# Ten instead of eight slots for the edge matrices of a message-passing network

## The chip, the cores and the metric

The kernel is written for one core of a Trainium2 chip. It is one program with five instruction streams: TensorE (PE, with its weight loads as PEld), VectorE (DVE), ScalarE (ACT), GpSimd (POOL) and SyncE (SP), which issues most DMAs. Streams run in order and wait for each other on semaphores. The metric is the device time of one execution in microseconds; the time before is the median of three runs.

## What the kernel computes

Four graph networks run one after the other on the same graph (100,000 nodes of 32 features, 25,000 edges sorted by destination), each behind a layer norm and added to `x`. The change concerns the third one:

```python
h = out = relu(n_feat @ lin0_w.T + lin0_b)
eh  = relu(e_feat @ en1_w.T + en1_b)                       # 25,000 x 128
w_e = (eh @ en2_w.T + en2_b).reshape(-1, 32, 32)           # one 32x32 matrix for each edge
for _ in range(6):
    msg = einsum('ei,eio->eo', out[src], w_e)              # each edge's state by its own matrix
    agg = segment_sum(msg, dst) + conv_bias
    h = out = gru_cell(relu(agg), h)
```

All of `w_e` is 25,000 times 1,024 floats, some 100 MB. It is computed once and read in each of the six steps.

## The kernel before

**Tiling.** Edges lie in four quarters `t` of 6,272 columns; a tile of 128 partitions holds 32 features of each of the four quarters. The columns are cut into 14 blocks: one of 128 columns, one of 256, eleven of 512 and a last one of 256. In the text they are blocks 0 to 13. `net` in DRAM holds the edge matrices, 16 pieces for each block ("pairs" 0 to 15, `PAIRS`), each of 128 partitions by 1,024 floats in a full block: 512 KB.

**Stages.** Setup, then stage WE, which writes `net` with the weight tile `en2` (L1407 reads it), then the first two networks, then six message passes P5 to P10, then the rest. P5 is the first message pass; it also ends the second network (L2637 to L2649: it reads `x` and degrees for each block and stores `x`). P6 to P10 are the "GRU passes": each also does the GRU step of the pass before. The last GRU step and the fourth network follow.

**A block of a message pass.** PE copies the block's state into four PSUM banks (`copies4`, L1090). DVE then goes through the 16 pairs in `column_messages`: for each it waits for the load of that pair and multiplies it in place by the state (L2206). Behind pair 1 it makes the scan over the edges of the block before (L2137), and behind pairs 3, 8, 10, 11 and 13 pieces of the GRU step of the two halves (L2166, L2181, L2186, L2190). PE sums the products over partitions in four groups of four pairs (`edge_sums4`, L1101): group 0 is pairs 0 to 3, and so on. PE's order in a GRU pass is: transposes of the next block's gathered rows (L1039), the GRU's reset product (L1616, L1618), group 0, update and hidden products (L1622 to L1630), group 1, the same products for the other half, group 2, `copies4` of the next block, group 3. Each pair that PE has summed raises the semaphore `rd`, four in quick succession at the end of a group.

**Loads.** Pairs lie in slots. Pair number `n`, counted through all passes, goes to slot `n % WIDE`, and SP issues its load when `rd` says that pair `n - WIDE` has been summed:

```python
sp.wait_ge(sig["rd"][S_], q.n("rd", S_, i, k) + 1 - WIDE + CREDIT)
settle(sp)
sp.dma_start(ring[slot][:, 0:2 * wd(i)], net[n:n + 1, :, 0:2 * wd(i)] ...).then_inc(dma["ld_w"][slot], 16)
```

Six slots lie in the tile `ring`, two in `blocks4`. Since pairs come free four at a time, eight slots mean that the end of group `g` lets SP issue the four loads two groups further on. Before a pass, `first_matrices` issues the loads of its first `WIDE` pairs. In P5 SP also stores `x` of the next block ahead of pair 14's load (L634, waits for `xb`), and behind pair 15's load it reads `x` and degrees of the block after that (L624, L628; the first waits for the store to have landed).

**Between passes.** The scan's results go to a table in DRAM (L1724, L587), and POOL gathers rows of it for the next pass with 16 indirect DMAs for each full block (L887); these fill `gathered`, of which two buffers turn.

Of the kernel before, what the change touches and what calls it, by code (L numbers as in the profile page):

```python
# [22 lines left out]
P = 128  # L23
W = P
WB = 512
# [6 lines left out]
STEPS = 6  # L32
TILES = Q * T
BIG = 1 << 22
CREDIT = 8

ALU = mybir.AluOpType
ACT = mybir.ActivationFunctionType
# [40 lines left out]
LANES = 2  # L79
CHAINS = LANES * WB // W  # L80
RING = 6
WIDE = 8
CHUNKS = D * D // P
PAIRS = T * CHUNKS // 2
LEAD = PAIRS // 2
# [169 lines left out]
def gnn_kernel(nc, ins, out):  # L255
# [4 lines left out]
    EB = len(SIZES)  # L260
# [29 lines left out]
    with ExitStack() as ctx:  # L290
        def sb(name, shape, dt=F32):
            return ctx.enter_context(nc.sbuf_tensor(name, shape, dt))
# [3 lines left out]
        def sems(names, n=2):  # L296
            return {k: [ctx.enter_context(nc.semaphore(f"{k}{u}")) for u in range(n)] for k in names}
# [9 lines left out]
        dma = sems([k for k in LOADS + STORES if k not in SHARED and k not in ("ld_w", "st_we", "ld_n", "st_out", "st_tab", "ld_ea")])  # L307
# [1 line left out]
        dma["ld_ea"] = sems(["ld_ea"], 1)["ld_ea"]  # L309
        dma["ld_g0"] = sems(["ld_g0"], 4)["ld_g0"]  # L310
        dma.update(sems(["st_we"], RING))
        dma.update(sems(["ld_w"], WIDE))
        dma.update({k: dma[SHARED[k]] for k in ("st_tab4", "ld_x1")})
        dma.update(sems(["ld_n", "st_out"], LANES))
        s_const, s_idx, s_bd, s_start, s_slot, s_settled = one("s_const"), one("s_idx"), one("s_blockdiag"), one("s_start"), one("s_slot"), one("s_settled")
# [17 lines left out]
        blocks4 = sb("blocks4", [P, T, WB])  # L333
# [3 lines left out]
        tab_in, tab_out = w[3], [w[4][0], w[4][1], w[2][0], w[2][1]]  # L337
        ring_all = sb("ring", [P, RING * 2 * WB])
        ring = [ring_all[:, k * 2 * WB:(k + 1) * 2 * WB] for k in range(RING)]
        ring += [blocks4[:, 2 * k:2 * k + 2, :].rearrange("p c e -> p (c e)") for k in range(WIDE - RING)]  # L340

        picked = [[ring[k][:, c * WB:c * WB + WB] for k in (0, 1)] for c in (0, 1)]
        Z = [[ring[2][:, k * WB:k * WB + WB] for k in (0, 1)], [xb[k][:] for k in (0, 1)]]
# [4 lines left out]
        spread_bf = sb("spread_bf", [P, T, P], BF16)  # L348
        en1 = sb("en1", [D, P])
        en2 = sb("en2", [P, D * D])  # L350
        en2b = sb("en2b", [P, CHUNKS])
        rel_w = sb("rel_w", [P, 2, D * R])
        tv = sb("tv", [P, SLOT_TILES, T])
# [90 lines left out]
        def matrix_load(q, i, k):  # L444

            n = [p_[name] for name in MESSAGE_PASSES].index(q) * EB * PAIRS + i * PAIRS + k
            return n % WIDE, n // WIDE

        by_column = [(t, m) for m in range(PAIRS // T) for t in range(T)]

        def settle(eng):

            eng.sem_inc(s_settled, 1)

        def ready(eng, kind, u, n):

            eng.wait_ge(sig[kind][u], n + 1 + CREDIT)
            if eng is nc.sync or eng is nc.gpsimd:
                settle(eng)

        def spent(eng, kind, u, n, depth=1):

            eng.wait_ge(sig[kind][u], n + 1 - depth + CREDIT)
            if eng is nc.sync or eng is nc.gpsimd:
# [82 lines left out]
        def _(sp):  # L547

            for kind in SIGNALS:
                for u in (0, 1):  # L550
                    if kind not in SHARED and sig[kind][u]:
                        sp.sem_inc(sig[kind][u], CREDIT)

# [40 lines left out]
            def edge_matrices(q, i, k):  # L594

                t, m = by_column[k]
                n, (slot, _) = i * PAIRS + t * (PAIRS // T) + m, matrix_load(q, i, k)
                sp.wait_ge(sig["rd"][S_], q.n("rd", S_, i, k) + 1 - WIDE + CREDIT)
                settle(sp)
                sp.dma_start(ring[slot][:, 0:2 * wd(i)], net[n:n + 1, :, 0:2 * wd(i)].rearrange("a p f -> p (a f)")  # L600
                             ).then_inc(dma["ld_w"][slot], 16)

            def first_matrices(name):

                for k in range(WIDE):
                    edge_matrices(p_[name], 0, k)

            def gru_io(name):

                for i in range(EB):  # L610
                    for k in range(0 if i else WIDE, PAIRS):
                        edge_matrices(p_[name], i, k)

            def conv_io(name):
# [3 lines left out]
                def load(i):  # L618
                    for u in SPACES:
                        if i:  # L620
                            sp.wait_ge(sig["ln_c"][u], q.n("ln_c", u, i - 1) + 1 + CREDIT)
                            settle(sp)
                        stored(sp, "st_x", u, q.n("st_x", u, i))
                        sp.dma_start(fit(xb[u], i), x_sp[u, :, col(i)]).then_inc(dma["ld_x"][u], 16)  # L624
                        if i:
                            sp.wait_ge(sig["c1b"][u], q.n("c1b", u, i - 1) + 1 + CREDIT)
                            settle(sp)
# [405 lines left out]
        def _(pe):  # L1033
# [59 lines left out]
            def edge_sums4(q, i, m):  # L1093

                if m == 0:
                    pe.wait_ge(sig["scan"][S_], q.n("scan", S_, i) + CREDIT)
                pe.wait_ge(sig["pr"][S_], q.n("pr", S_, i, T * m + T - 1) + 1 + CREDIT)
                for c in (0, 1):
                    for t in range(T):
                        slot, _ = matrix_load(q, i, T * m + t)  # L1100
                        last = mm(message[t * D:t * D + D, 0:wd(i)], adders[2 * m + c], ring[slot][:, c * wd(i):(c + 1) * wd(i)],  # L1101
                                  start=(m == 0 and c == 0), stop=(m == PAIRS // T - 1 and c == 1))
                        if c == 1:
                            last.then_inc(sig["rd"][S_], 1)
# [984 lines left out]
        def _(dve):  # L2089
# [107 lines left out]
            def column_messages(q, i, between):  # L2197

                for k in range(PAIRS):
                    slot, turn = matrix_load(q, i, k)  # L2200
                    t = by_column[k][0]
                    dve.wait_ge(dma["ld_w"][slot], 16 * (turn + 1))
                    dve.wait_ge(sig["hrm"][S_], q.n("hrm", S_, i, t) + 1 + CREDIT)
                    pair = ring[slot][:, 0:2 * wd(i)].rearrange("p (c e) -> p c e", c=2)
                    state = fit(copied4[t], i).rearrange("p (a e) -> p a e", a=1).to_broadcast([P, 2, wd(i)])
                    v.tensor_tensor(pair, pair, state, ALU.mult).then_inc(sig["pr"][S_], 1)  # L2206
                    if k == 1 and i:
                        edge_scan(q, i - 1)
                    if k in between:
                        between[k]()  # L2210
                if i == EB - 1:
                    edge_scan(q, i)
# [603 lines left out]
```

## Time and profile before

| | |
|---|---|
| time, median of 3 runs | 7517.26 us (7503.6 to 7530.14) |
| profiled execution, first to last instruction | 7532.3 us |
| PE busy | 5555.1 us (74%) |
| DVE busy | 4513.6 us (60%) |
| POOL busy | 3534.7 us (47%) |
| ACT busy | 2474.8 us (33%) |
| message pass P5, first pair to last | 2613.9 to 3029.6 us |
| GRU passes P6 to P10, first pair to last | 3063.8 to 5022.4 us |

The shares are averages over stages with different limits. The message passes take about a third of the span, and there the order of the engines is another one: in a GRU pass of some 366 us DVE is busy for 306 us and PE for 289. Between two passes 33 us go by. Times in the views are counted from the first instruction of the profiled execution.

### The profile page before, as it was taken

Reading aid. Unit: us, or ns where it says so; the run is one execution under the profiler, and the core shown is the slowest. Engines: PE = TensorE matmul, PEld = TensorE weight load, DVE = VectorE, ACT = ScalarE, POOL = GpSimd, SP = SyncE. Lnnn points to the kernel's source line nnn. Section 1 sums busy time; section 2 is a strip of 40 time slices with the busy share of each in tenths; the row PEclk is TensorE's granted clock in tenths of the full one; section 3 lists DMA queues with packets and bytes.
Section 4 is the critical chain, followed back from the end, with each engine's and each line's share of the span. In section 5 each row is a group of like instructions: output and inputs, shape, how many; then the busy total and the mean of one; then the engine's idle time right before and its main releaser. Section 6 shows DMA issues by size and latency. Waiting matters only on the chain.

```text
span 7532.3 us, 70951 instructions
## 1 busy us (share of the span) xinstructions
PE 5555.1 (74%) x21045; PEld 2547.8 (34%) x21045; DVE 4513.6 (60%) x6673; ACT 2474.8 (33%) x4074; POOL 3534.7 (47%) x3814
## 2 busy tenths in 40 slices
PE   1896888444568766786868786866675787999998
PEld 0343444222223322323232323223454433444343
DVE  5465333123446578686869696863575545656666
ACT  1564333111223311211211121223321255666665
POOL 3777773667656453544535353636207566500000
PEclk9997888665558878898989898987797888999999
DMA  5001555232456588786868686861100001000000
GB/s 168 12 10 45 199 205 203 79 88 79 112 133 176 147 304 309 235 315 222 318 229 317 227 321 231 314 224 38 40 15 16 20 13 27 26 20 23 20 21 20
DMA packets 572066, 1039.69 MB, mean 138 GB/s; under 512 B 112302, under 2 KB 306499, under 8 KB 570788
## 3 DMA queue, kind: packets, MB, share of 16 engines
q1 hardware_dynamic: 458724, 976.22, 37.6%
q0 software_dynamic: 112960, 58.94, 4.7%
q8 instruction: 171, 2.80, 0.2%
q14 instruction: 211, 1.73, 0.1%
HBM read 828.11 MB, written 222.61 MB: 139 GB/s over the span
## 4 chain that ended last, share of the span: by engine, by line
PE 41%; POOL 14%; issue 13%; DVE 13%; DMA 12%; ACT 5%; SPq 1%; DVEq 0%; POOLq 0%; ACTq 0%
POOL gathered L887 11%; DMA ring<-net 6%; PE ps L1407 5%; PE ps L1101 4%; PE ps L1039 4%; PE ps L1189 3%; DVE ring L2206 2%; PE ps L1190 2%; PE ps L1194 2%; POOL edge_rows L1021 2%; PE ps L1162 2%; PE ps L1530 1%; PE ps L1171 1%; PE ps L1184 1%; DMA table<-w 1%
## 5 line engine op out<-in xcount | busy, mean ns | idle before, releaser
L887 POOL DMA_INDIRECT gathered<-table,idx_slot x2156 | 2090.3, 970 | 1067.9 <-issue 547.6
L2206 DVE TENSOR_TENSOR ring<-ring,ps 128x1024 f32<-128x1024 f32 (+2 forms) x1008 | 1064.3, 1080 | 319.5 <-DMA ring<-net 274.2
L1101 PE MATMUL ps<-ring,mats 128*32 128x512 f32 (+2 forms) x4032 | 669.9, 637 | 295.4 <-DVE ring L2206 228.8
L1039 PE MATMUL ps<-mats,gathered 128*128 128x128 f32 x1029 | 203.4, 337 | 590.7 <-DMA gathered<-table,idx_slot 550.2
L879 POOL COPY idx_slot<-idx_row 128x16 int32<-128x16 int32 (+2 forms) x154 | 31.9, 207 | 1111.1 <-SPq L592 1073.8
L2273 DVE SCALAR_TENSOR_TENSOR x_block<-ps,bias,blocks 128x512 f32<-128x512 f32 x300 | 224.4, 748 | 373.4 <-PE ps L1194 373.2
L1194 PE MATMUL ps<-ring,wts 128*128 128x512 f32 x600 | 345.8, 660 | 118.5 <-ACT blocks L1778 118.2
L1101 PEld LDWEIGHTS ps<-ring,mats 128*32 128x32 f32 x4032 | 152.7, 121 | 731.1 <-issue 549.7
L1039 PEld LDWEIGHTS ps<-mats,gathered 128*128 128x128 f32 x1029 | 135.4, 167 | 732.4 <-DMA gathered<-table,idx_slot 584.9
L1407 PE MATMUL ps<-w,en 128*128 128x512 f32 (+2 forms) x896 | 379.2, 583 | 0.0
L1189 PE MATMUL ps<-ring,wts 128*128 128x512 f32 x600 | 339.4, 649 | 41.0 <-ACT ring L1792 32.2
L2206 DVE TENSOR_TENSOR blocks<-blocks,ps 128x1024 f32<-128x1024 f32 (+2 forms) x336 | 351.5, 1080 | 25.6 <-DMA blocks<-net 24.4
L2489 DVE TENSOR_SCALAR ring<-ps,en2b 128x512 f32<-128x512 f32 (+2 forms) x224 | 153.2, 684 | 307.4 <-PE ps L1407 306.1
L2279 DVE TENSOR_TENSOR x_block<-ring,blocks 128x512 f32<-128x512 f32 x300 | 207.4, 691 | 200.6 <-ACT blocks L1785 200.5
L1785 ACT ACTIVATE blocks<-x_block,bias 128x512 f32<-128x512 f32 x300 | 217.0, 723 | 332.3 <-DVE x_block L2273 332.0
L1190 PE MATMUL ps<-ring,wts 128*128 128x512 f32 x600 | 324.3, 623 | 0.0
L1101 PE MATMUL ps<-blocks,mats 128*32 128x512 f32 (+2 forms) x1344 | 311.2, 588 | 0.0
L2137 DVE TENSOR_TENSOR_SCAN scan<-keep,scan,ps 128x512 f32<-128x512 bf16 (+1 forms) x126 | 144.1, 1144 | 266.1 <-PE ps L1437 237.8
L1039 PE MATMUL ps<-mats,w 128*128 128x128 f32 x687 | 162.3, 388 | 171.3 <-DVE w L2118 99.5
L2040 ACT ACTIVATE w<-ps,bias 128x512 f32<-128x512 f32 (+2 forms) x140 | 88.7, 634 | 574.1 <-PE ps L1634 574.1
L999 POOL DMA_INDIRECT gathered<-table,idx_slot x196 | 193.9, 989 | 143.3 <-PE ps L1039 78.3
L1407 PEld LDWEIGHTS ps<-w,en 128*128 128x128 f32 x896 | 176.2, 206 | 209.1 <-issue 186.6
(313 smaller groups left out, 11966.1 us busy)
## 6 DMA issues: line engine op xcount, KB each, us to landing
ring<-net SPq DMA_DIRECT2D x792, 512.0 KB, 4.3
blocks<-net SPq DMA_DIRECT2D x264, 512.0 KB
net<-ring SPq DMA_DIRECT2D x176, 512.0 KB, 2.8
gathered<-table,idx_slot POOLq DMA_INDIRECT x2352, 3.6
ring<-net SPq DMA_DIRECT2D x144, 256.0 KB, 3.2
table<-w SPq DMA_DIRECT2D x143, 256.0 KB, 2.7
ring<-d_sp SPq DMA_DIRECT2D x100, 256.0 KB, 4.2
x_sp<-x_block SPq DMA_DIRECT2D x79, 256.0 KB
```

What stands on the lines that cost most here:

```text
L887: pool.indirect_dma_start(dests(k), None, rows, bass.IndirectOffsetOnAxis(ap=dst[:, k:k + 1], axis=0)).then_inc(done, 16)
L999: pool.indirect_dma_start(G[t % 2][S_][:, k * P:k * P + P], None, table4.rearrange("r t f -> (r t) f"), bass.IndirectOffsetOnAxis(ap=slot[ ...
L1039: last = nc.tensor.transpose(dst[:, k * P:k * P + P], src[:, k * P:k * P + P], mat["ident"])
L1101: last = mm(message[t * D:t * D + D, 0:wd(i)], adders[2 * m + c], ring[slot][:, c * wd(i):(c + 1) * wd(i)], start=(m == 0 and c == 0), sto ...
L1189: mm(gate_a[c], wt["hr"], n_state[c], start=True, stop=True).then_inc(sig["gr"][c], 1)
L1190: mm(gate_b[c], wt["hz"], n_state[c], start=True, stop=True).then_inc(sig["gz"][c], 1)
L1194: mm(gate_a[c], wt["hn"], n_state[c], start=True, stop=True).then_inc(sig["ghn"][c], 1)
L1407: mm(fit((pB, pC)[k % 2][b], i), en2[:, c * P:c * P + P], fit(w[0][t % 2], i), start=True, stop=True).then_inc(sig["wep"][b], 1)
L1785: f(n_reset[c], n_change[c], ACT.Tanh, bias=one_col("nn")).then_inc(sig["n"][c], 1)
L2206: v.tensor_tensor(pair, pair, state, ALU.mult).then_inc(sig["pr"][S_], 1)
L2273: v.scalar_tensor_tensor(n_change[c], gate_a[c], one_col("hn"), n_reset[c], ALU.add, ALU.mult).then_inc(sig["rh"][c], 1)
L2279: v.tensor_tensor(n_change[c], n_state[c], n_reset[c], ALU.subtract).then_inc(sig["u1"][c], 1)
```

## The change

Two slots more: pair `n` goes to slot `n % 10`, and its load waits for pair `n - 10`. Slot 8 is the tile `en2`, which stage WE reads last; slot 9 is new memory, `ring_end`. Two completion semaphores of the new slots are those of WE's stores (`st_we`), so that their counts start higher (`loads_before`). `CREDIT` is the value that every semaphore gets at the start; it must not be under `WIDE`. No instruction is added or taken away on PE, DVE, ACT or POOL, and the loads stay 1,344.

```diff
-CREDIT = 8
+CREDIT = 10
...
-WIDE = 8
+WIDE = 10
+OWN_LOADS = 8
...
-        dma.update(sems(["ld_w"], WIDE))
+        dma.update(sems(["ld_w"], OWN_LOADS))
+        dma["ld_w"] = dma["ld_w"] + dma["st_we"][0:WIDE - OWN_LOADS]
+        loads_before = [0] * OWN_LOADS + [1 + len(range(n, EB * PAIRS, RING)) for n in range(WIDE - OWN_LOADS)]
...
-        ring += [blocks4[:, 2 * k:2 * k + 2, :].rearrange("p c e -> p (c e)") for k in range(WIDE - RING)]
+        ring += [blocks4[:, 2 * k:2 * k + 2, :].rearrange("p c e -> p (c e)") for k in range(OWN_LOADS - RING)]
...
+        ring += [en2[:], sb("ring_end", [P, 2 * WB])[:]]
...
-            return n % WIDE, n // WIDE
+            return n % WIDE, loads_before[n % WIDE] + n // WIDE
```

SP's queue in P5, from the first load of block 2 to the first of block 3, before. `ring` and `blocks` are slots, `x_sp` and `d_sp` are `x` and degrees in DRAM, brackets hold what a row waits for:

```order
L600 DMA ring<-net 128x1024 [waits rd0] x6
L600 DMA blocks<-net 128x1024 [waits rd0] x2
L600 DMA ring<-net 128x1024 [waits rd0] x6
L634 DMA x_sp<-x_block 128x512 [waits xb0]
L634 DMA x_sp<-x_block 128x512 [waits xb1]
L600 DMA blocks<-net 128x1024 [waits rd0] x2
L624 DMA x_block<-x_sp 128x512 [waits ln_c0,st_x0]
L628 DMA d_block<-d_sp 128x512 [waits q50]
L624 DMA x_block<-x_sp 128x512 [waits ln_c1,st_x1]
L628 DMA d_block<-d_sp 128x512 [waits q51]
L600 DMA ring<-net 128x1024 [waits rd0] x6
```

The same stretch of SP's queue after the change (`en` is slot 8, `ring_end` slot 9):

```order
L604 DMA ring<-net 128x1024 [waits rd0] x4
L604 DMA blocks<-net 128x1024 [waits rd0] x2
L604 DMA en<-net 128x1024 [waits rd0]
L604 DMA ring_end<-net 128x1024 [waits rd0]
L604 DMA ring<-net 128x1024 [waits rd0] x6
L638 DMA x_sp<-x_block 128x512 [waits xb0]
L638 DMA x_sp<-x_block 128x512 [waits xb1]
L604 DMA blocks<-net 128x1024 [waits rd0] x2
L628 DMA x_block<-x_sp 128x512 [waits ln_c0,st_x0]
L632 DMA d_block<-d_sp 128x512 [waits q50]
L628 DMA x_block<-x_sp 128x512 [waits ln_c1,st_x1]
L632 DMA d_block<-d_sp 128x512 [waits q51]
```

The stores still stand behind fourteen loads of the block, and the reads behind sixteen: nothing moves in the queue. What moves is the value of `rd` that each load waits for, two pairs lower.

SP's queue at the end of P6, with the first loads of P7 (128 columns wide, so 128x256) and the first table stores, before:

```order
L600 DMA ring<-net 128x512 [waits rd0] x6
L600 DMA blocks<-net 128x512 [waits rd0] x2
L600 DMA ring<-net 128x256 [waits rd0] x6
L600 DMA blocks<-net 128x256 [waits rd0] x2
L587 DMA table<-w 128x128 [waits q70]
```

The same place after the change:

```order
L604 DMA ring<-net 128x512 [waits rd0] x6
L604 DMA blocks<-net 128x512 [waits rd0] x2
L604 DMA en<-net 128x256 [waits rd0]
L604 DMA ring_end<-net 128x256 [waits rd0]
L604 DMA ring<-net 128x256 [waits rd0] x6
L604 DMA blocks<-net 128x256 [waits rd0] x2
L591 DMA table<-w 128x128 [waits q70]
```

Ten instead of eight loads of the next pass now stand ahead of the table's stores.

## Rows read from the trace of the kernel before

**Rows 1.** Waits, whole run: engine, line, waited for: us in total, times, longest.
```profile
DVE ring L2206 <- DMA ring<-net: 274.2, 171, 8.2
```

**Rows 2.** Timeline, DVE, P6: start, us, instruction, [idle before <- what ended it].
```profile
3191.83 1.22 DVE L2206 TENSOR_TENSOR ring<-ring,ps 128x1024 f32<-128x1024 f32 x1 [1.38 <-PE ps L1090]
3193.23 1.22 DVE L2206 TENSOR_TENSOR ring<-ring,ps 128x1024 f32<-128x1024 f32 x1 [0.17 <-DMA ring<-net]
...
3218.63 2.51 DVE L2206 TENSOR_TENSOR ring<-ring,ps 128x1024 f32<-128x1024 f32 x2 [1.75 <-DMA ring<-net]
```

**Rows 3.** Windows of 1 us: busy of each engine, PE clock, DMA share, GB/s.
```profile
2712.00:2713.00 1.00, 1.00 (x12) 0.25 (x8) 1.00 (x2) 0.07 (x1) 0.84 (x1) 0.83 1.05 425
3214.00:3215.00 1.00, 0.89 (x9) 0.30 (x2) 1.00 (x2) 0.00 (x0) 0.69 (x2) 1.00 0.09 33
3217.00:3218.00 1.00, 0.98 (x8) 0.33 (x8) 0.00 (x0) 0.00 (x0) 0.70 (x2) 1.00 1.03 397
```

**Rows 4.** Line L2206, P6 blocks 3 to 12: count, then idle before it, by releaser.
```profile
L2206 DVE TENSOR_TENSOR ring<-ring,ps x121: 690/1214/1223, 3136.2 to 3411.0; 128x1024 f32<-128x1024 f32 x120, 128x512 f32<-128x512 f32 x1
...
  DMA ring<-net: 16.2, 16
  PE ps L1090: 10.7, 6
```

**Rows 5.** The same idle time in P10, blocks 3 to 12 (4732 to 5006).
```profile
  DMA ring<-net: 18.5, 14
  PE ps L1090: 4.6, 3
```

**Rows 6.** Windows of blocks 3 to 12 in P5 and in P6, columns as Rows 3.
```profile
2697.10:3013.20 316.10, 202.20 (x1053) 73.03 (x1055) 260.84 (x371) 50.30 (x100) 127.14 (x136) 0.80 0.88 316
...
3136.20:3411.00 274.80, 226.19 (x1042) 75.56 (x1042) 246.58 (x251) 52.48 (x80) 129.22 (x139) 0.95 0.88 314
```

**Rows 7.** Timeline, P7 block 1: PE's transposes, SP's loads, DVE's pair 8.
```profile
3489.41 1.12 PE L1039 MATMUL ps<-mats,gathered 128*128 128x128 f32 x4 [7.78 <-DMA gathered<-table,idx_slot]
...
3495.22 5.42 SPq L600 DMA_DIRECT2D ring<-net  x6
...
3497.73 0.69 DVE L2206 TENSOR_TENSOR ring<-ring,ps 128x512 f32<-128x512 f32 x1 [7.31 <-DMA ring<-net]
```

**Rows 8.** Line L2206, P6: idle before it in blocks 0 and 1, 2, 13.
```profile
  DMA ring<-net: 17.7, 6
...
  DMA ring<-net: 4.1, 3
...
  DMA ring<-net: 3.7, 4
```

**Rows 9.** Line L2206, P5 blocks 3 to 12 (2697 to 3013): idle before it.
```profile
  DMA ring<-net: 38.2, 16
  DMA blocks<-net: 12.2, 14
```

**Rows 10.** Timeline, P5 block 3 into 4: SP's queue and DVE.
```profile
2706.46 8.51 SPq L600 DMA_DIRECT2D ring<-net  x6
2715.08 0.84 SPq L634 DMA_DIRECT2D x_sp<-x_block  x2
...
2721.01 0.32 SPq L624 DMA_DIRECT2D x_block<-x_sp  x1
...
2722.90 8.30 SPq L600 DMA_DIRECT2D ring<-net  x6
...
2729.94 1.22 DVE L2206 TENSOR_TENSOR ring<-ring,ps 128x1024 f32<-128x1024 f32 x1 [4.40 <-DMA ring<-net]
```

**Rows 11.** The chain that ended last, P6 block 2 and P7 block 1: start, us, what.
```profile
3106.44 6.07 DMA gathered<-table,idx_slot
...
3485.86 3.50 DMA gathered<-table,idx_slot
```

**Rows 12.** Line L887, P6 blocks 0 to 3: count, ns min/median/max.
```profile
L887 POOL DMA_INDIRECT gathered<-table,idx_slot x41: 940/944/1227, 3062.2 to 3114.7; - x41
```

## Prediction

> **What bounds the kernel now.** I read four views in this order: the table of waits, for who waits for a load of `net`; DVE's timeline in one GRU pass, for where in a block that happens; windows of one microsecond, for whether the DMA engines are full or idle at that time; and the line of the waiting instruction by stretch, for the sums. The table gives the size of the matter: DVE waited 274.2 us before L2206 for loads into `ring` [rows 1]. The timeline shows where [rows 2]. Every block opens with a gap that is not the loads' doing: PE can copy the new state into the banks only when DVE has read the old one, and then DVE sits idle for 1.38 us. I call this the floor of a block. Behind it come waits for loads: 0.17 us in one block, and in the next the gap of the opening itself is drawn out to 1.75. In such a stretch DVE otherwise runs without a gap: it is busy for 246.58 of 274.80 us over ten blocks, PE for 226.19 [rows 6]. So DVE is the bound of a GRU pass, and a wait of DVE there lengthens the pass one for one.
>
> Are the loads late because the engines are full, or because nobody issues them? Both in turn [rows 3]. While loads are in the queue the engines' share is 1.03 to 1.05 at 397 and 425 GB/s; just before a group's end it falls to 0.09, because SP stands at its wait for `rd` and nothing is left in the engines' queue. Over ten blocks the share is 0.88 in P5 as in P6 [rows 6]. There is a tenth of the time left, and it lies where loads could have been issued had there been a slot.
>
> **What the change does to a block.** The loads are the same, and no row of any engine is added. The end of group g used to release loads 4g+8 to 4g+11 and now releases 4g+10 to 4g+13. DVE, which reaches group g's end with about two pairs done beyond it, so finds four pairs landed or under way instead of two. Half of the loads (numbers 0 and 1 in each four) are issued a whole group sooner; the other half are released by the same group as before but find the engines' queue ahead of them shorter.
>
> At the engines' full rate (397 GB/s [rows 3]) a load of 0.524 MB takes 1.3 us, so the two pairs of extra lead are worth 2.6 us of transfer; DVE needs 2 x 1.22 us for them [rows 2]. The waits in the timeline are below that [rows 2], so most go. Term by term:
>
> *GRU passes, blocks 3 to 12.* DVE's idle time before L2206 is 26.9 us in P6 [rows 4] and 23.1 in P10 [rows 5]; these are the first and the last of five passes, which add to 121.1 over 54 block starts (in four of the five stretches the 121st instruction is the first of the next block). The floor is 54 x 1.38 = 74.5, so 46.6 us hang on loads. I take 40; the rest stays as small waits like the 0.17.
>
> *GRU passes, blocks 0 and 1.* 17.7 us in P6 [rows 8], so some 88 in five. Most of it is the long wait before pair 8, 7.31 us in P7, and the rows say what is behind it: PE waited 7.78 us for the gathered rows of block 2, could sum group 0 only then, and SP issued the next load at 3495.22 [rows 7]. Behind pair 8 stands a piece of the GRU step that needs those same rows. Two more slots let DVE do pair 8 before the wait and then wait for PE instead. I take 3 us; the ends are 0 and 14, the latter if pairs 8 and 9 (0.69 each [rows 7]) were free in ten blocks.
>
> *GRU passes, block 2.* 4.1 us in P6 [rows 8], less the floor 2.7, in five passes 14. The next gather is still late there (it lands 6.07 us after its issue [rows 11]), so I take 7.
>
> *GRU passes, block 13.* It has no other work beside it and is a chain from group to load to DVE to group. 3.7 us in P6 [rows 8], in five passes 18.5. Pairs 8 to 13 are then issued by group 0 or earlier; pairs 14 and 15 still wait for group 1. I take 11.
>
> *P5, blocks 3 to 12.* 50.4 us before L2206 [rows 9], less ten floors: 36.6. Here SP itself is held up. It issues the stores of `x` at 2715.08, stands until 2721.01 for them to land, reads the next `x`, and only at 2722.90 issues the next block's first load; DVE waits 4.40 us for it [rows 10]. With ten slots pair 13's load, and with it the stores, go out with group 0 instead of group 1, some 7 us sooner (2706.46 and four issues, instead of 2715.08 [rows 10]), so that they have landed when the reads come up. The change thereby adds a wait: SP now comes to L638 when DVE may still be at work on `xb` behind pair 4. Queued behind it are pairs 14 and 15, the reads and the next block's pairs; all of them need group 1, which ends later, so this costs nothing; were `xb` later than group 1, each microsecond of that would stand before the next block's first load. But P5 has little room: 0.88 of 316.1 us is 278 us in which the engines move bytes, and DVE's own need is 260.8 plus ten floors, 275 us [rows 6]. Two users that need 278 and 275 do not mesh without loss. I take 292, which is 24 less than now; the ends are 0 and 36.6.
>
> The Trainium skill, HBM Reference, section Specifications (TRN2), gives a core some 358 GB/s of its stack when the neighbour streams too, and about 425 when it streams alone. With 10.2 MB a block (sixteen pairs, six tiles of `x` and degrees, the gathers) P5's ten blocks could not go below 285 us by the first figure, and the term would end at 31 instead of 36.6. The windows at 397 and 425 GB/s [rows 3] agree with the second.
>
> *P5, the other blocks.* They are built like those of a GRU pass, where one block 2 and one block 13 hold 2.7 + 3.7 = 6.4 us; I take 5, with ends at 0 and 10.
>
> *Edits with no cost.* `en2` is read last in stage WE, so no load waits for it. The two additional loads ahead of the table's stores are small (128 KB) and wait for the same group 3 of block 13 as their predecessors did. The higher `CREDIT` changes start values alone.
>
> The sum is 40 + 3 + 7 + 11 + 24 + 5 = 90 us. The profiled execution spans 7532.3 us, which would become 7442; its span is 15 us above the median of the three runs, so from 7517 I forecast **7427 us**. With all terms at their ends it would be 47 + 14 + 14 + 18 + 37 + 10 = 140 us less, 7377; with none, 7517.
>
> **Rivals.**
>
> *Half of it.* Only the loads that are released a group sooner gain; the others, pairs 14, 15, 2 and 3 of each block, still come late and DVE stops at them instead. For it: the releases come four at a time, so two slots are half a step. Against it: the engines work through loads in order, and a load that finds less ahead of it lands sooner too. Half of 90 gives 7472.
>
> *PE takes the wait over (the change does nothing).* PE sums group 2 only behind ten products of the GRU step, which themselves wait for DVE's piece at pair 8; if DVE comes sooner to pair 11, it may just wait sooner for PE. PE is busy for 226 of 275 us [rows 6]. Against it: the block that began at 3191.83 had one load wait of 0.17 us and PE kept up with it, the next block starting 26.8 us later [rows 2] where the ten blocks average 27.5 [rows 6]. If nothing is left of the gain, 7517, and around 7505 with the last blocks alone.
>
> *The gathers are slowed (slower than before).* POOL's indirect DMAs use the same sixteen engines. At the start of each of the six passes the gathers of blocks 1 to 3, some 32 DMAs, are what the pass waits for [rows 7]. With a fuller queue of loads each could be issued and land later. A landing took 3.50 us in one place and 6.07 where loads were queued [rows 11]; an issue took 0.94 us and at most 1.23 [rows 12]. If every landing on the path lost 2.57 us (3 a pass) and every issue 0.29 (32 a pass) that is 17 us a pass, 102 in six, against a gain of 90; a quarter more than that is 128, and the time 7517 - 90 + 128 = 7555. It decides from 15 us a pass on. Against it: POOL's issues are no slower in the median (0.94 us) over a stretch that has loads queued in a good part of it [rows 12], and the loads of blocks 0 and 1 are small (128 and 256 KB).
>
> The Trainium skill, DMA: Bandwidth & Descriptors, section Queues, rings and completion order, says that an engine takes turns between its queues packet by packet. By that rule a gather waits for a packet of the loads' queue and not for all of the loads, and this rival's chance would be nearer to 0.03; no run here shows it.
>
> **How the numbers follow.** The forecast has 0.66, with a range of its own from 7400 to 7455; half of it 0.18; PE takes it over 0.10; the gathers 0.06. Repeated runs lay within 13 us of their median, and what a measurement can tell from no change is about 0.3%, 23 us, so 7495 and 7540 are the limits. The first two cases are faster: 0.84, and a little of the third, 0.01. The rest of the third is within: 0.09. The fourth is slower: 0.06. The range that leaves out 2 in 10 reaches from 7375 (all terms at their ends) to 7495 (past the half).
>
> **What the profile of the changed kernel would show.** DVE's waits for `net` in the table of waits fall from 274 us to 120 or less, with the waits for L1090 taking over the floor: 40 or more blocks should open with about 1.4 us that PE ended. Blocks 3 to 12 of P6 take 26.6 us on average instead of 27.5, those of P5 29.2 instead of 31.6. The wait before pair 8 of blocks 0 and 1 stays, but is ended by PE (L1630) and stands before the GRU piece (L2166, L2170 in the changed kernel) rather than before the product. In P5 SP issues the stores some 7 us sooner after the block's start and no longer stands before the reads. The DMA share in blocks 3 to 12 rises above 0.9. The prediction is wrong if DVE's waits for loads go and the blocks stay as long (then PE is the bound), if the waits stay (then the engines are), or if PE waits clearly longer for `gathered` at the starts of the passes.

## The result and the profile after

The changed kernel takes **7401.9 us** (median of 5 runs, 7391.9 to 7414.9) against 7527.9 for the kernel before on the same chip: a ratio of 0.9842, 95% interval 0.9828 to 0.9856. The forecast was 7427, the range 7375 to 7495. The profiled execution spans 7413.1 us, 119.2 less than before.

DVE's waits before its products, from the table of waits of the changed kernel (engine, line, waited for: us in total, times, longest):

```profile
DVE ring L2210 <- PE ps L1094: 60.9, 46, 2.1
DVE ring L2210 <- DMA ring<-net: 23.2, 22, 2.8
DVE blocks L2210 <- PE ps L1094: 21.4, 16, 1.9
DVE en L2210 <- PE ps L1094: 21.0, 16, 1.9
DVE blocks L2210 <- DMA blocks<-net: 6.6, 4, 4.3
DVE en L2210 <- DMA en<-net: 6.6, 5, 2.2
DVE ring_end L2210 <- DMA ring_end<-net: 2.9, 5, 1.7
```

The 274.2 us of [rows 1] are down to 23.2; over all tiles that hold slots, 298.6 are down to 39.3. In their place stands PE's copy (L1094, L1090 before) in 78 of the 84 block starts: the floor that the prediction spoke of. The windows of blocks 3 to 12 of P5 and of P6 (busy us of each engine, PE clock, DMA share, GB/s) answer to [rows 6]:

```profile
2701.43:2986.65 285.22, 207.24 (x1070) 74.98 (x1067) 258.17 (x370) 50.36 (x100) 128.34 (x137) 0.79 0.97 350
3108.03:3366.80 258.77, 217.13 (x1042) 74.07 (x1042) 244.20 (x251) 52.53 (x80) 130.66 (x141) 0.99 0.92 332
```

Ten blocks of P5 went from 316.10 to 285.22 us, ten of P6 from 274.80 to 258.77, and the DMA share rose from 0.88 to 0.97 and 0.92. DVE's timeline of one block in P6 (start, us, instruction, [idle before]) answers to [rows 2]; the rows of the block's second half are left out:

```profile
3212.03 2.35 DVE L2210 TENSOR_TENSOR blocks<-blocks,ps 128x1024 f32<-128x1024 f32 x2 [1.34 <-PE ps L1094]
3214.30 1.27 DVE L2141 TENSOR_TENSOR_SCAN scan<-keep,scan,ps 128x512 f32<-128x512 bf16 x1
3215.49 1.20 DVE L2210 TENSOR_TENSOR en<-en,ps 128x1024 f32<-128x1024 f32 x1
3216.60 1.21 DVE L2210 TENSOR_TENSOR ring_end<-ring_end,ps 128x1024 f32<-128x1024 f32 x1
...
3234.34 2.34 DVE L2210 TENSOR_TENSOR ring<-ring,ps 128x1024 f32<-128x1024 f32 x2
3238.03 2.35 DVE L2210 TENSOR_TENSOR ring<-ring,ps 128x1024 f32<-128x1024 f32 x2 [1.34 <-PE ps L1094]
```

One gap of 1.34 us, ended by PE, and no other that the view marks. All 45 blocks from 3 to 11 of the five GRU passes now look like this and last 26.00 to 26.05 us, where before each had its own length between 26.4 and 30.1.

The change by stretch, counted between the starts of the blocks' first products in both traces, the last block of a pass up to the start of its last product (us):

| stretch | before | after | change | foretold (ends) |
|---|---|---|---|---|
| GRU passes, blocks 3 to 12 (50) | 1362.0 | 1293.7 | -68.3 | -40 (0 to 47) |
| GRU passes, blocks 0 and 1 | 230.5 | 222.8 | -7.7 | -3 (0 to 14) |
| GRU passes, block 2 | 140.9 | 138.1 | -2.8 | -7 (0 to 14) |
| GRU passes, block 13 | 88.4 | 82.3 | -6.1 | -11 (0 to 18) |
| P5, blocks 3 to 12 | 316.1 | 285.2 | -30.9 | -24 (0 to 37) |
| P5, other blocks | 99.0 | 88.1 | -10.9 | -5 (0 to 10) |
| between the passes | 171.0 | 173.0 | +2.0 | 0 |
| before P5 and behind P10 | 5124.5 | 5129.9 | +14.2 and -8.8 | 0 |

### The profile page after: what moved, and what is told of

Its sections match the earlier page's. It is cut to its first block, busy times and chain, and to the rows that moved or that the text cites. A ratio compares the mean times of both kernels' runs of the same rounds, so it can differ in the third digit from the quotient of the medians.

```text
span 7413.1 us, 70951 instructions
## 1 busy us (share of the span) xinstructions
PE 5529.2 (75%) x21045; PEld 2544.4 (34%) x21045; DVE 4496.8 (61%) x6673; ACT 2478.7 (33%) x4074; POOL 3539.8 (48%) x3814
## 4 chain that ended last, share of the span: by engine, by line
PE 36%; DVE 22%; issue 16%; POOL 15%; DMA 6%; ACT 5%; SPq 1%; DVEq 0%; POOLq 0%; ACTq 0%
POOL gathered L891 11%; DVE ring L2210 6%; PE ps L1411 5%; PE ps L1043 4%; PE ps L1193 2%; POOL pair_slot L940 2%; PE ps L1194 2%; PE ps L1198 2%; DVE blocks L2210 2%; POOL edge_rows L1025 2%; PE ps L1105 1%; PE ps L1534 1%; DVE scan L2141 1%; PE ps L1166 1%; DMA table<-w 1%
## 5 line engine op out<-in xcount | busy, mean ns | idle before, releaser
L2210 DVE TENSOR_TENSOR ring<-ring,ps 128x1024 f32<-128x1024 f32 (+2 forms) x808 | 838.5, 1077 | 84.6 <-PE ps L1094 60.9
L1043 PE MATMUL ps<-mats,gathered 128*128 128x128 f32 x1029 | 205.3, 339 | 593.4 <-DMA gathered<-table,idx_slot 553.6
L1105 PE MATMUL ps<-ring,mats 128*32 128x512 f32 (+2 forms) x3232 | 522.4, 613 | 149.4 <-DVE ring L2210 102.6
L1198 PE MATMUL ps<-ring,wts 128*128 128x512 f32 x600 | 344.5, 658 | 126.7 <-ACT blocks L1782 126.5
L1043 PEld LDWEIGHTS ps<-mats,gathered 128*128 128x128 f32 x1029 | 137.1, 168 | 735.6 <-DMA gathered<-table,idx_slot 587.7
L1193 PE MATMUL ps<-ring,wts 128*128 128x512 f32 x600 | 332.3, 636 | 39.8 <-ACT ring L1796 31.1
L1194 PE MATMUL ps<-ring,wts 128*128 128x512 f32 x600 | 316.5, 610 | 0.0
L2210 DVE TENSOR_TENSOR blocks<-blocks,ps 128x1024 f32<-128x1024 f32 (+2 forms) x268 | 282.4, 1083 | 28.1 <-PE ps L1094 21.4
L1105 PE MATMUL ps<-blocks,mats 128*32 128x512 f32 (+2 forms) x1072 | 259.7, 611 | 48.5 <-DVE ring_end L2210 48.5
L2170 DVE SCALAR_TENSOR_TENSOR w<-ps,bias,w 128x512 f32<-128x512 f32 (+2 forms) x168 | 114.1, 679 | 299.3 <-PE ps L1634 168.0
L1105 PE MATMUL ps<-en,mats 128*32 128x512 f32 (+2 forms) x536 | 255.9, 606 | 49.5 <-DVE ring L2210 49.5
```

The lines of the kernel that those rows point to most:

```text
L1043: last = nc.tensor.transpose(dst[:, k * P:k * P + P], src[:, k * P:k * P + P], mat["ident"])
L1193: mm(gate_a[c], wt["hr"], n_state[c], start=True, stop=True).then_inc(sig["gr"][c], 1)
L1194: mm(gate_b[c], wt["hz"], n_state[c], start=True, stop=True).then_inc(sig["gz"][c], 1)
L1198: mm(gate_a[c], wt["hn"], n_state[c], start=True, stop=True).then_inc(sig["ghn"][c], 1)
```

## The experiments

Two theories stood at the start. *Lead*: with eight slots DVE meets loads that were issued in time but lie behind others of the same burst; a pair more in hand is enough, and behind that DVE is the bound. *SP's stand*: in P5 the gain comes from the stores of `x`, which go out a group sooner. Rivals are named in each expectation. Ratios are to the kernel before on the same chip, with 95% intervals; "GRU" is the fifty blocks 3 to 12 of the five GRU passes, "P5" its ten; both are from one profiled execution of each kernel.

### One slot instead of two, and one more

```diff
-WIDE = 10
+WIDE = 9
-        ring += [en2[:], sb("ring_end", [P, 2 * WB])[:]]
+        ring += [en2[:]]
```

> Nine slots: the kernel with ten, without its new memory, so that only the old weight tile en2 is added to the eight. A load is then released by the pair nine back: one load in four (the first of each group) is issued a group sooner, three by the same group as with eight. The stores of x in P5 still go out with group 1, as with eight slots. Theory 'lead' (each slot gives DVE one pair, 1.3 us of transfer, in hand, and the small waits in the middle of the GRU passes need little more than that; P5 needs its stores out sooner, which only the tenth slot brings): GRU passes, blocks 3 to 12, about 26.4 us a block (27.24 with eight, 25.87 with ten); P5, blocks 3 to 12, about 30.8 (31.6 and 28.5); together some 65 us under the kernel before, 7463. Rival 'equal shares' (each slot is worth the same everywhere): GRU blocks 26.55, P5 blocks 30.1. Rival 'only a whole step counts' (loads not released a group sooner gain nothing): GRU blocks 26.9, P5 31.2, 7495.

Measured: 0.9852 (0.9828 to 0.9876); GRU 1297.6 us, P5 301.5, in its windows:

```profile
2699.04:3000.58 301.54, 198.50 (x1062) 70.91 (x1058) 259.02 (x371) 50.20 (x100) 127.14 (x136) 0.82 0.92 333
3124.11:3382.49 258.38, 215.03 (x1042) 73.67 (x1042) 244.32 (x250) 52.52 (x80) 128.58 (x140) 1.00 0.93 334
```

The first slot alone brings 64.4 of the GRU passes' 68.3 us: 25.95 us a block, under every number expected. All three theories had the shares wrong there; the lead needed is less than one pair. Three loads in four are still released by the same group as with eight slots, and they gain too (3.7 us of late loads are left in the fifty blocks): "only a whole step counts" falls. In P5 the first slot brings 14.6 of 30.9.

For the eleventh slot:

```diff
-        G = [[sb(f"gathered{k}{u}", [P, WB])[:] for u in SPACES] for k in (0, 1)]
+        pair_g = sb("gathered_d", [P, 2 * WB])
+        G = [[sb(f"gathered{k}0", [P, WB])[:], pair_g[:, k * WB:k * WB + WB]] for k in (0, 1)]
-        ring += [en2[:], sb("ring_end", [P, 2 * WB])[:]]
+        ring += [en2[:], sb("ring_end", [P, 2 * WB])[:], pair_g[:]]
```

> Eleven slots: beside the ten, the two tiles that hold gathered rows of the second space before the message passes, laid side by side, are the eleventh. Theory 'DVE is the bound now': blocks 3 to 12 of the GRU passes stay at 26.00 us each, as with ten; the last block and P5, which still wait for loads with ten slots (P5 some 10 us of its 27 idle before products, the last blocks 12 in five passes), gain some 10 us together: 7392. Rival 'loads still bound': the slots keep giving about half of what the ninth and tenth gave, 30 us, 7372. Rival 'no room on the DMA engines': nothing changes, 7402.

Measured: 0.9802 (0.9780 to 0.9823), 7386.2 us; GRU 1293.3, P5 285.1, both as with ten. The profile shows what it gains over ten slots in block 2 of the GRU passes (138.1 to 127.3 in five) and in the last blocks (82.3 to 76.5). The loads are no bound of the long stretches any more. That P5 would gain too was wrong: in its ten blocks the 9.3 us of waits for loads that ten slots leave are gone, but DVE's waits for PE grew from 18.1 to 27.8 us. Why PE comes later there was not looked into.

### The stores of `x` in P5

```diff
# eight slots, early stores
-                        if k == PAIRS - 3 and i + 1 < EB:
+                        if k == PAIRS - 5 and i + 1 < EB:
# ten slots, late stores
-                        if k == PAIRS - 3 and i + 1 < EB:
+                        if k == PAIRS - 2 and i + 1 < EB:
```

> The kernel before (eight slots), but in P5 SP issues the stores of the next x behind pair 11's load instead of pair 13's, so with group 0 and not with group 1, as ten slots do. Theory 'SP's stand' (most of P5's gain came from the stores having landed when the reads of x come up): P5, blocks 3 to 12, falls from 31.6 to about 29.6 us, the GRU passes stay, 7507. Rival 'lead' (P5 gained by the two pairs in hand, the stores have little to do with it): P5 31.2, 7523.

Measured: 0.9974 (0.9962 to 0.9986); P5 303.1 us, 30.3 a block, between the theory's 29.6 and the rival's 31.2.

> Ten slots, but in P5 the stores of the next x are issued behind pair 14's load, which with ten slots is released by group 1: the stores go out as late as they did with eight slots. Theory 'SP's stand': P5, blocks 3 to 12, rises from 28.5 to about 30.3 us, the rest stays, 7420. Rival 'lead': P5 stays within 0.3 us a block, 7403.

Measured: 0.9852 (0.9827 to 0.9877); P5 298.0 us, 29.8 a block, nearer to the theory; GRU 1293.5. The stores' time is worth 13.0 us in these ten blocks with eight slots and 12.8 with ten; the slots are worth 18 either way. SP's queue shows it, first with ten slots (block 3, which began at 2701.43), then with ten and late stores (block 3 from 2697.36), with DVE's next block:

```profile
2712.90 0.96 SPq L638 DMA_DIRECT2D x_sp<-x_block  x2
2720.07 0.80 SPq L604 DMA_DIRECT2D ring<-net  x2
2721.17 0.32 SPq L628 DMA_DIRECT2D x_block<-x_sp  x1
```

```profile
2714.85 0.84 SPq L638 DMA_DIRECT2D x_sp<-x_block  x2
2715.80 0.41 SPq L604 DMA_DIRECT2D ring<-net  x1
2719.45 0.32 SPq L628 DMA_DIRECT2D x_block<-x_sp  x1
...
2727.19 1.22 DVE L2210 TENSOR_TENSOR ring<-ring,ps 128x1024 f32<-128x1024 f32 x1 [3.06 <-DMA ring<-net]
```

With ten slots the read of `x` follows the last load at once. With late stores SP stands from the end of its last load's issue at 2716.21 to 2719.45, the next block's first loads wait behind it in SP's queue, and DVE waits 3.06 us for them, where with early stores it waits 2.00 us at the same place, for PE.

To close the square, nine slots were given early stores too (behind pair 12's load):

> Nine slots, and in P5 the stores of x behind pair 12's load, which nine slots release with group 0. The runs so far give for blocks 3 to 12 of P5: eight slots with late stores 316.1 us, with early stores 303.1; ten with late stores 298.0, with early ones 285.2; nine with late stores 301.5. Theory 'two shares that add' (the stores cost some 13 us whatever the number of slots; the lead of one slot is worth nearly what two are): about 288.5 here, and the whole some 15 us under nine slots, 0.983 of the kernel before. Rival 'the tenth slot counts in P5 by its lead': 295 or more.

Measured: 0.9846 (0.9831 to 0.9861); P5 294.7 us, near the rival. So the two shares do not add at nine. A reason that fits, but was not tested: with nine slots load 13 is still in the burst at group 1's end, and the next block's first load lies behind three pairs and `x`, with ten behind two.

### The bytes of a load

```diff
-                sp.dma_start(ring[slot][:, 0:2 * wd(i)], net[n:n + 1, :, 0:2 * wd(i)].rearrange("a p f -> p (a f)")
+                sp.dma_start(ring[slot][:, 0:wd(i)], net[n:n + 1, :, 0:wd(i)].rearrange("a p f -> p (a f)")
```

> The kernel before (eight slots), but each load of an edge matrix carries only the first half of its columns (256 KB instead of 512 KB in a full block); the products still read the whole slot, so the other half is what the slot held before. Nothing else changes: the same releases, the same number of loads, the same DVE and PE work. Theory 'transfer' (with eight slots the loads of a group are issued in time, and are late by the time the engines need for the bytes in front of them): GRU passes, blocks 3 to 12, fall to 26.0 us a block, 1295 to 1305 us for the fifty. Rival 'issue' (they are late because SP issues them late and a load takes its time to land whatever its size): 26.8 or more, 1340 and up.

This kernel and the last one of this section leave out half of each edge matrix, so they do not compute the network; they serve for their times alone.

Measured: 0.9799 (0.9776 to 0.9822); GRU 1292.9 us, P5 298.0. Eight slots with half the bytes run the GRU passes like ten slots with all of them, from the same releases: the time for the bytes, a load's own and those ahead of it, was what made it late, not the time from a release to its issue. P5 stops at 298.0, where ten slots with late stores stand. The last run takes both away:

> Eight slots, loads of half the bytes (the products read what the slot held before in the other half), and the early stores of early_stores_eight. With eight slots and half loads P5's blocks 3 to 12 took 298.0 us, as many as with ten slots and late stores, so the transfer was gone there and what was left should be SP's stand for the stores. Theory 'two causes, transfer and stand': without either, 285 us or a little less (DVE's own work of 258, ten gaps of 1.35 and its other waits of 8 come to 280). Rival 'something else holds P5 at 298 with eight slots': 295 or more.

Measured: 0.9792 (0.9766 to 0.9817); P5 286.1 us, GRU 1292.4. P5's windows, with half loads and late stores, then with half loads and early ones:

```profile
2698.44:2996.46 298.02, 208.39 (x1060) 73.97 (x1058) 258.27 (x371) 50.20 (x100) 127.49 (x137) 0.79 0.63 195
```

```profile
2688.54:2974.59 286.05, 209.88 (x1070) 77.45 (x1066) 257.68 (x370) 50.48 (x100) 128.87 (x139) 0.77 0.67 202
```

Transfer and stand together account for P5's gain: without either it takes what ten slots reach. Nor is 285 a limit of the DMA engines: nearly the same time comes out at 202 GB/s as at 350, and the last experiment goes below it with whole loads.

### The edits without cost

```diff
-CREDIT = 8
+CREDIT = 10
+        ring_end = sb("ring_end", [P, 2 * WB])
```

> The kernel before with eight slots, but with the new 4 KB a partition allocated and not used, and the higher start value of the counters: the edits that the prediction took at no cost, alone. Expected by the theory: no change, 7525 to 7540 with the kernel before at 7535, and the stages ahead of P5 as long as before. Rival: where the tiles lie in memory, or the start values, move the time by 0.3% or more either way.

Measured: 1.0002 (0.9989 to 1.0015); GRU 1369.1, P5 317.7. The memory and the start values move nothing. P5 began at 2618.8 us in this profile. Over the fourteen profiles of this case it began between 2613.9 (the kernel before) and 2628.1 (the changed one), with eight slots at 2616.0 and at 2624.0, with ten at 2615.7 and at 2627.2. So the 14 us by which the changed kernel came later to P5 are a difference between executions; what makes it was not looked into.

### What the floor is worth, with eight slots and with ten

```diff
-                pe.wait_ge(sig["pr"][S_], q.n("pr", S_, i, -1) + 1 + CREDIT)
                 for t in range(T):
+                    pe.wait_ge(sig["pr"][S_], q.n("pr", S_, i, t - T) + 1 + CREDIT)
                     mm(fit(copied4[t], i), ...
```

> The same edit of PE's copies in the kernel before, with eight slots. Theory 'ring of eight is the bound there' (the loads come from the releases, and the releases from DVE's pairs, so a DVE that arrives sooner finds the loads no sooner): most of the floor comes back as waits for net, blocks 3 to 12 of the GRU passes stay at 26.7 to 27.2 us, in fifty blocks 1335 to 1362; the whole 7505 to 7530. Rival 'the two gaps add': the fifty blocks fall by 60 us as with ten slots, 7465.

Measured: 0.9999 (0.9987 to 1.0010); GRU 1374.2 us, no shorter than the other kernels with eight slots. The floor is gone, and loads stand in its place:

```profile
3195.49 1.22 DVE L2206 TENSOR_TENSOR ring<-ring,ps 128x1024 f32<-128x1024 f32 x1 [2.74 <-DMA ring<-net]
3196.90 1.22 DVE L2206 TENSOR_TENSOR ring<-ring,ps 128x1024 f32<-128x1024 f32 x1 [0.19 <-DMA ring<-net]
```

> Ten slots, and PE copies the state of the next block into each of the four banks as soon as DVE has read that bank for the last time (behind pair 12, 13, 14 and 15), where it waited for pair 15 ahead of all four. Theory 'DVE is the bound': the gap of 1.35 us at each block's start goes, and ten slots have the room for it: blocks 3 to 12 of the GRU passes fall from 25.87 to about 24.7 us, in fifty blocks from 1294 to 1235; P5 gains some 5 and the other blocks some 10 to 15 us; about 7325. Rival 'loads again': DVE without its gap is faster than the loads, the gap comes back as waits for net: 25.5 and more a block, 7385.

Measured: 0.9789 (0.9769 to 0.9809), 7389.3 us; GRU 1270.9, P5 286.8. The time is near the rival's 7385, but for another cause than it named: the floor goes, no load is late, and 0.75 us of the gain come back two pairs on, where DVE's scan waits for PE's sums of the last group:

```profile
3184.94 2.35 DVE L2210 TENSOR_TENSOR ring<-ring,ps 128x1024 f32<-128x1024 f32 x2
3188.04 1.28 DVE L2141 TENSOR_TENSOR_SCAN scan<-keep,scan,ps 128x512 f32<-128x512 bf16 x1 [0.75 <-PE ps L1105]
```

So the scan was put one pair later in the block, with ten slots and with eleven:

```diff
-                    if k == 1 and i:
+                    if k == 2 and i:
                         edge_scan(q, i - 1)
```

> Ten slots, PE's copies bank by bank as in banks_apart_ten, and DVE's scan of the last block's sums behind pair 2 of the next block instead of pair 1, since in banks_apart_ten DVE stood 0.75 us a block ahead of the scan for PE's sums of the last group. Theory 'DVE is the bound': blocks 3 to 12 of the GRU passes fall from 1270.9 to some 1235 us (24.7 each), P5 and the others by a few; about 35 us under banks_apart_ten, 0.974 of the kernel before. Rival 'PE is the bound' (it was busy 224 of 250 us there): the wait comes back at another instruction, 1265 and more. Rival 'the loads': waits for net come back, since a block would move 8.4 MB in 24.7 us, 340 GB/s for the matrices alone.

> The same with eleven slots. If loads are no bound with ten, the GRU blocks 3 to 12 are as with ten; block 2 and the last blocks gain as eleven_slots did against ten (11 and 6 us in five passes): 0.971 of the kernel before. If loads are the bound with ten, the fifty blocks fall here below those of ten.

Measured: with ten 7336.4 us, 0.9728 (0.9715 to 0.9741), GRU 1239.2, P5 286.0; with eleven 7323.0 us, 0.9712 (0.9698 to 0.9725), GRU 1232.3, P5 280.9. DVE's timeline with ten slots has no gap around the scan, and the window of P6's ten blocks shows DVE busy for all but 3 us:

```profile
3170.45 3.48 DVE L2210 TENSOR_TENSOR ring<-ring,ps 128x1024 f32<-128x1024 f32 x3
3173.85 1.27 DVE L2141 TENSOR_TENSOR_SCAN scan<-keep,scan,ps 128x512 f32<-128x512 bf16 x1
```

```profile
3096.25:3343.44 247.19, 228.02 (x1038) 77.87 (x1038) 244.29 (x250) 52.49 (x80) 131.38 (x142) 0.99 0.95 348
```

PE is not the bound at 228 of 247 us, and the DMA engines move 348 GB/s. DVE is the bound. Now a few loads are late again with ten slots (6.5 us in the fifty blocks) and none with eleven, so the eleventh slot is worth something in these blocks only once DVE's gap is gone. Block 2 did not gain as foretold: it takes 130.1 us in five passes with eleven slots and 125.4 with ten, so the 11 us of the first comparison of ten and eleven are not the slot's for certain. Eleven slots with both edits beat both kernels, by 2.9% and by 1.3%.

## Why the prediction was right, and where it was not

**The bound and the mechanism** hold. DVE bounds a GRU pass, its waits for loads lengthened it, and two slots took them away; "one for one" was too little, as the next paragraph shows. The nine-slot and half-byte runs show the cause from two sides. TensorE's clock is not what did it: over P6's ten blocks the mean granted clock is 0.95 of the upper level (2.4 GHz) before and 0.99 after, but with eight slots and PE's copies bank by bank it is 0.98 and the blocks still take 274.5 us.

**The size of the GRU term (40, ends 0 and 47; measured 68.3)** is the step that failed, and it failed beyond its end. The 68.3 are made of three parts. First, DVE's waits for loads: counted gap by gap in the trace of before, the gaps before L2206 are 122.1 us in the fifty blocks, 67.4 of them floor (50 x 1.35, the floor as the changed kernel shows it); 54.7 hung on loads where the rows of the view gave 46.6. The view lists the longer waits of the tile `ring`; 57 gaps below 0.15 us and the tile `blocks` are not in [rows 4, 5], and the floor was taken at 1.38 (at 54 block starts). All 54.7 went, where the prediction kept 6.6 back. Second, 10.6 us of DVE's busy time: 246.58 us in P6 [rows 6] became 244.20, with the same instructions. The prediction took a wait to cost its idle time; it costs more (below). Third, 3.0 us of waits ahead of the scan and the GRU step, which went as well.

The profile of before lay low besides: the four profiles with eight slots and whole loads have 1362.0, 1369.1, 1374.2 and 1376.7 us in these blocks. With nine or more slots, or half the bytes, they are 1292 to 1298 in every kernel that kept the floor. Single profiles of kernels with eight slots also differ by 4 us in block 2 (137.1 to 141.2 in five passes) and in block 13 (88.4 to 92.5 in those that keep the floor), so the small terms below are known no better than that.

**P5 (24; measured 30.9).** The loss that the prediction allowed for two users that need 278 and 275 us (it took 292) was too large: they mesh at 285.2, with the DMA engines at 0.97. The cause named was right and only part of it: 13 us are the stores, 18 the lead. The time from the start of SP's last load to its read of `x` shrank from 4.2 to 1.8 us on average rather than to the 0.6 of a block without a stand; in five of nine blocks it was still 1.3 to 4.4. The wait that the change adds at L638 cost nothing, as foretold: SP goes on there within 0.22 us of the load ahead. The sentence worked out from the Trainium skill, HBM Reference, section Specifications (TRN2), ended this term at 285 us by the figure for two streaming cores, and 285.2 was measured. That is a coincidence: the sentence counted 102 MB in these blocks, the window has 99.8 (350 GB/s in 285.22 us), which makes 279 us by that figure; with half the bytes P5 takes 286.1; and with eleven slots and the later scan it takes 280.9, in 100 us of which (2854.70 to 2954.70) the DMA engines moved 368 GB/s, more than the figure.

**The other terms.** *P5's other blocks*: 10.9 against 5, past the end of 10; the two causes are the same, and early stores alone bring 7.4 of it with eight slots. *Blocks 0 and 1*: 7.7 against 3. As foretold the wait before pair 8 moved to the GRU piece, which answers to [rows 7] (PE, then DVE, P7 block 1):

```profile
3443.89 1.11 PE L1043 MATMUL ps<-mats,gathered 128*128 128x128 f32 x4 [9.65 <-DMA gathered<-table,idx_slot]
3451.26 1.02 PE L1634 MATMUL ps<-h,wts 128*128 128x512 f32 x2
...
3441.21 2.06 DVE L2210 TENSOR_TENSOR ring<-ring,ps 128x512 f32<-128x512 f32 x3 [0.18 <-DMA ring<-net]
3452.33 0.75 DVE L2170 SCALAR_TENSOR_TENSOR w<-ps,bias,w 128x512 f32<-128x512 f32 x1 [9.05 <-PE ps L1634]
```

*Block 2*: 2.8 against 7: here the second rival is right in small, and PE takes part of the wait over (1.3 to 1.5 us before L2170 in each of the five). *Block 13*: 6.1 against 11; 12.1 us of late loads are left, of which eleven slots take 3.6, and DVE's wait for PE ahead of the scan grew from 7.5 to 11.0 us, which the prediction did not count.

**The rivals.** "Half of it" falls with nine slots. "PE takes the wait over" falls for the fifty blocks, but it is what happens at the starts and ends of the passes: almost wholly in blocks 0 and 1, as the prediction itself had it (the products' waits for loads into `ring` fell from 89.4 to 4.6 us, and the wait of L2170, L2166 before, for PE grew from 4.9 to 83.8), and in part in blocks 2 and 13. "The gathers are slowed" falls: PE's waits for `gathered` ahead of its transposes are 553.6 us where they were 550.2, and blocks 0 and 1, which wait for them, became shorter.

The sum was 90 us; the message passes gave 124.6 in the profiles and the medians differ by 126.1: too small by the GRU term above all, while blocks 2 and 13, forecast 9 us too high, hid a little of that. The time came out 25 us under the forecast, inside the range.

## What to carry to other kernels

When a ring of buffers is released in groups and the consumer waits a little in many places, count every gap, the short ones too, and price each at more than its idle time; the first slot more can then bring nearly all, and later ones only help where another cause of lateness remains. A queue that issues loads in order also issues whatever else the program put there: where a store and the wait for its landing stand, and which release lets them go, was worth two fifths of P5's gain. And a gap that is always there (the floor) is worth nothing while the loads bound the block, and 4% of the block afterwards, here with the scan moved as well: try the cheap edit again once the other bound is gone.

## What the runs showed of the hardware

A wait costs DVE more than the profile's idle time. Two products with no wait between them start 1.13 us apart although each lasts 1.21: the second starts 0.08 before the first one's recorded end. In the trace of before, P6:

```profile
3202.12 2.34 DVE L2206 TENSOR_TENSOR blocks<-blocks,ps 128x1024 f32<-128x1024 f32 x2
3204.49 1.22 DVE L2206 TENSOR_TENSOR ring<-ring,ps 128x1024 f32<-128x1024 f32 x1
```

The first two take 2.34 together (1.13 and 1.21). The third follows 0.03 us after their end, so 1.24 behind its predecessor: a gap of 0.03, which the timeline does not even mark, cost 0.11. Behind the block starts, 108 products of these fifty blocks had a gap before and none has one after; 108 x 0.08 is 8.6 of the 10.6 us of busy time that went. Two other kernels with eight slots agree: 105 and 114 such gaps with 1231.8 and 1233.2 us of busy time, against none with 1221.2 after the change. The Trainium skill, VectorE: DVE Perf Modes, section "The DRAIN you can't avoid", has an operation that is not held start before the one ahead of it is flushed; the 1.13 against 1.21 agree.

The DMA engines carried 350 to 357 GB/s over 280 us of P5 at a share of 0.97 to 0.98, beside DVE at 258 of 285 us: two users that are both about nine tenths busy or more cost each other little here, as the 286.1 us with the DMA engines at 0.67 show.
